# New places for several steps in the program orders of VectorE and ScalarE

## What was changed

In the attention part, VectorE has the second residual addition (unit 3) ahead of the row maximum, the statistics of stage a behind it, and the low part of the second norm (`split_xl2`) first in units 5 and 10, where it stood later in units 5 and 11. ScalarE writes the full-precision copy of that norm (`norm2_full`) right behind its high part instead of in the next unit. In the last block, the preparation of the first MoE tiles takes other units, and `rstd3(0)` on GpSimd moves up. In a MoE tile, `low_part` moves from step 2 to step 1 (the first tile keeps step 2), the routing starts at step 3 instead of 4 and stands always behind the weighting of its step, and ScalarE copies the sum (`sum_out`) at step 1 behind `prepare` instead of at step 2 ahead of it. No instruction is added or removed.

```diff
@@ -59,7 +59,8 @@
 
 
 
-PREP_AT = {9: 0, 11: 1, 15: 2}
+PREP_AT = {8: 0, 10: 1, 15: 2}
+NORM_AT = {5: (0, 0), 6: (0, 2), 11: (1, 0), 13: (1, 2)}
 
 TAIL_AT = {0: 0, 1: 1, 4: 2, 7: 3, 8: 4, 9: 5, 10: 6, 11: 7, 12: 8, 13: 9, 14: 10, 15: 11, 16: 12, 18: 13}
 TWO_CBANKS = max(TAIL_AT) // STAGES + 1
@@ -567,8 +568,6 @@
 
         @block.scalar
         def _(act):
-            N2 = [at + 1 for kind, _, _, at in C_ORDER if kind == "tx"]
-
             def copy_probs(n, u, fill):
                 h, k = u % HEADS, t_fill(n, u, fill)
                 act.wait_ge(pv_filled, k + 1)
@@ -666,23 +665,18 @@
             def mlp_item(n, kind, half, c):
                 if kind == "tx":
                     norm2(n, half)
-                    if n == BLOCKS - 1:
-                        norm2_full(n, half)
+                    norm2_full(n, half)
                 elif kind == "w1":
                     hidden(n, half, c)
                     hidden_full(n, half, c)
 
             def iteration(n, par, has_a, has_c):
                 for u in range(UNITS):
-                    if not has_a and u in (9, 13):
-                        norm3(u // 13, range(HT))
                     if u >= 3 and u % 2 == 1:
                         copy_attention(n, u // 2 - 1)
                     elif u == 1 and has_c:
                         copy_attention(n - 1, TILES - 1)
                     copy_probs(n, u, 0)
-                    if u in N2 and has_c:
-                        norm2_full(n - 1, N2.index(u))
                     if u + 1 < UNITS:
                         exps(n, par, u + 1)
                     elif has_a:
@@ -694,6 +688,9 @@
                         norm1(n + 1, u - A_T)
                     if not has_a and u in PREP_AT:
                         prepare(0, 0, PREP_AT[u])
+                    if not has_a and u in NORM_AT:
+                        g, t = NORM_AT[u]
+                        norm3(g, range(t, t + 2))
                     if has_c:
                         for kind, half, c, at in C_ORDER:
                             if at == u:
@@ -737,11 +734,11 @@
                         copy_attention(BLOCKS - 1, TILES - 1)
                     if g > 0 or p > 0:
                         hx_high(STAGES * g + p - 1)
-                    if p == 2 and g > 0:
-                        sum_out(g - 1)
                     prepared = (1 if g > 0 else 2, 3, 8)
                     if g + 1 < MTILES and p in prepared:
                         prepare(g + 1, 1 - par, prepared.index(p))
+                    if p == 1 and g > 0:
+                        sum_out(g - 1)
                     if g + 2 < MTILES and p in (4, 5):
                         norm3(g + 2, range(2 * (p - 4), 2 * (p - 4) + 2))
                     if g > 0 and p in (6, 7):
@@ -999,13 +996,14 @@
 
 
 
-            FIRST = {6: [("gather", 0)], 7: [("gather", 1)], 8: [("gather", 2)], 10: [("low", 0)],
-                     12: [("route", k) for k in range(1, 5)], 13: [("route", k) for k in range(5, 9)],
-                     14: [("end", k) for k in range(4)]}
-            AHEAD = {10: (1, 0), 11: (1, 1), 12: (1, 2), 14: (2, 0), 15: (2, 1)}
-            EARLY = {5: [("route", 3)], 6: [("route", 6)], 7: [("end", 2), ("end", 3)]}
-            NEXT = {2: [("low", 0)], 4: [("route", 1), ("route", 2)], 5: [("route", 4), ("route", 5)],
-                    6: [("route", 7), ("route", 8), ("end", 0), ("end", 1)]}
+            FIRST = {2: [("gather", 0)], 3: [("gather", 1)], 4: [("gather", 2)], 9: [("low", 0)],
+                     11: [("route", k) for k in range(1, 5)], 12: [("route", k) for k in range(5, 9)],
+                     13: [("end", k) for k in range(4)]}
+            AHEAD = {8: (1, 0), 9: (1, 1), 10: (1, 2), 14: (2, 0), 15: (2, 1)}
+            NEXT = {1: [("low", 0)], 3: [("route", 1), ("route", 2)], 4: [("route", 3), ("route", 4)],
+                    5: [("route", 5), ("route", 6)], 6: [("route", 7), ("route", 8), ("end", 0), ("end", 1)],
+                    7: [("end", 2), ("end", 3)]}
+            FIRST_NEXT = {2: NEXT[1], **{p: NEXT[p] for p in range(3, 8)}}
             LAST = {2: [0], 3: [1], 4: [2]}
 
             def tail(e):
@@ -1064,6 +1062,8 @@
 
             def iteration(n, par, has_a, has_c):
                 for u in range(UNITS):
+                    if has_c and u in (5, 10):
+                        split_xl2(n - 1, u // 10)
                     if has_a:
                         if 0 <= u - A_T + 1 < 2:
                             xnorm1(n + 1, u - A_T + 1)
@@ -1084,8 +1084,6 @@
                         if u == 4 and c % BATCH == 0 and c > 0:
                             split_w1(c // BATCH, False)
                             split_w1(c // BATCH, True)
-                        if u == 5:
-                            split_xl2(c, 0)
                         if u == 6:
                             stats2(c, 1)
                         if u == 7:
@@ -1099,15 +1097,11 @@
                         if u == 10:
                             gelu(c, 0, 3)
                         if u == 11:
-                            split_xl2(c, 1)
-                        if u == 11:
                             mlp_out(c, 0)
                         if u >= 13:
                             gelu(c, 1, u - 13)
                     if has_a and 0 <= u - A_QKV - 2 < QK:
                         qk_low(n + 1, u - A_QKV - 2)
-                    if has_a and 0 <= u - A_T + 3 < 2:
-                        stats1(n + 1, u - A_T + 3)
                     if not has_a:
                         prepare_first(u)
                     if not has_c and u in (9, 10):
@@ -1117,12 +1111,16 @@
                         nc.vector.tensor_copy(sel[:], self32).then_inc(consts_set, 1)
                     if has_c and u == UNITS - 1:
                         gelu(n - 1, 1, CHUNKS - 1)
+                    if has_c and u == 3:
+                        attention_out(n - 1, 1 - par, 1)
                     if u + 2 < UNITS:
                         maxes(n, u + 2)
                     elif has_a:
                         maxes(n + 1, u + 2 - UNITS)
-                    if has_c and u in (1, 3):
-                        attention_out(n - 1, 1 - par, u // 2)
+                    if has_c and u == 1:
+                        attention_out(n - 1, 1 - par, 0)
+                    if has_a and 0 <= u - A_T + 3 < 2:
+                        stats1(n + 1, u - A_T + 3)
                     if has_a and 0 <= u - A_T + 3 < 2:
                         var1(n + 1, u - A_T + 3)
                     if has_c and u == UNITS - 1:
@@ -1159,13 +1157,10 @@
                 par = g % 2
                 for p in range(STAGES):
                     up_mul(g, par, p)
-                    if g + 1 < MTILES:
-                        for what, k in EARLY.get(p, []):
-                            prepare(g + 1, 1 - par, what, k)
                     if p < PAIRS:
                         weigh(g, par, p)
                     if g + 1 < MTILES:
-                        for what, k in NEXT.get(p, []):
+                        for what, k in (NEXT if g > 0 else FIRST_NEXT).get(p, []):
                             prepare(g + 1, 1 - par, what, k)
                     if g > 0:
                         for part in LAST.get(p, []):
@@ -1250,9 +1245,10 @@
                 if n + 1 < BLOCKS:
                     rstd1(n + 1, 0)
                     rstd1(n + 1, 1)
+                else:
+                    rstd3(0)
                 if n > 0:
                     rstd2(n - 1, 1)
-            rstd3(0)
             rstd3(1)
             split_w2()
             for g in range(MTILES):
```

## The computation

```python
def _layer(x, ...):                       # twice
    xl = _ln(x, ln1_g, ln1_b)
    q, k, v = (xl @ wq + bq), (xl @ wk + bk), (xl @ wv + bv)
    q, k = rotary(q), rotary(k)
    probs = softmax(einsum('bqhd,bkhd->bhqk', q / sqrt(DPH), k))
    x = x + einsum('bhqk,bkhd->bqhd', probs, v) @ wo
    xl2 = _ln(x, ln2_g, ln2_b)
    hid = xl2 @ w1 + b1
    hid = hid * sigmoid(1.702 * hid)
    return x + hid @ w2
...
x = _layernorm(x + attention(x))
# routing: top 4 of sigmoid(x @ gate_w.T) + gate_b, weights normalised, times 2.5
# each expert: h = silu(x @ gate) * (x @ up); y += weight * (h @ w2_e.T); a shared expert too
x = _layernorm(x + moe(x))
```

## Baseline

| | before |
|---|---|
| median of 3 runs | 807.33 us (807.03 to 808.53) |
| profiled execution, its own time | 807.13 us |
| its span | 805.3 us |
| TensorE (PE) busy | 740.0 us, 92% |
| VectorE (DVE) busy | 539.0 us, 67% |
| ScalarE (ACT) busy | 542.5 us, 67% |
| GpSimd (POOL) busy | 167.2 us, 21% |
| share of the chain that ended last | PE 62%, DVE 18%, ACT 8%, issue 7% |

### One profiled run, no edit

How to read it: one execution, slowest core, us unless ns; L and a number is a source line. 1 busy time by engine, 2 the same in 40 slices (tenths; PEclk the granted TensorE clock), 3 DMA queues, 4 the chain that set the end, 5 groups by cost and what they waited for, 6 DMA issues and landing times.

```text
span 805.3 us, 15415 instructions
## 1 busy us (share of the span) xinstructions
PE 740.0 (92%) x5736; PEld 604.8 (75%) x5736; DVE 539.0 (67%) x1315; ACT 542.5 (67%) x1038; POOL 167.2 (21%) x208
## 2 busy tenths in 40 slices
PE   4499999999999999999999999989989998989895
PEld 2377778877887887788788778778757876777774
DVE  4466676487467649656764965766587767787675
ACT  2476687779758777875877787587556745665553
POOL 1010110010011001001100100010344446656464
PEclk9799999999999999999999999999999999999998
DMA  4906003301500420240042026000000000000000
GB/s 127 284 14 153 6 1 81 78 1 35 138 2 2 99 60 4 54 106 27 2 108 50 2 53 184 1 14 15 14 2 1 26 1 27 27 14 1 14 14 27
DMA packets 19882, 37.60 MB, mean 47 GB/s; under 512 B 3040, under 2 KB 3680, under 8 KB 19680
## 3 DMA queue, kind: packets, MB, share of 16 engines
q1 hardware_dynamic: 19808, 36.61, 17.5%
HBM read 9.34 MB, written 2.10 MB: 14 GB/s over the span
## 4 chain that ended last, share of the span: by engine, by line
PE 62%; DVE 18%; ACT 8%; issue 7%; DMA 2%; POOL 1%; SPq 1%; DVEq 0%; ACTq 0%; POOLq 0%
PE sc L324 10%; PE mcb L407 7%; PE sc L478 7%; PE ob L347 7%; PE tb L336 6%; PE ob L336 5%; PE tb L347 4%; PE mcb L401 4%; DVE x L816 3%; PE mab L368 3%; DVE pt L947 2%; ACT prob L583 2%; DVE nmax L760 2%; DVE pt L954 1%; PE mab L372 1%
## 5 line engine op out<-in xcount | busy, mean ns | idle before, releaser
L760 DVE TENSOR_REDUCE nmax<-sc 128x1 f32<-128x1024 f32 x128 | 156.4, 1222 | 137.5 <-PE sc L324 137.3
L324 PE MATMUL sc<-kst,qst 128*128 128x512 f32 x512 | 151.3, 418 | 10.3 <-DMA qst<-parts 10.3
L583 ACT ACTIVATE prob<-sc,nmax 128x1024 f32<-128x1024 f32 x128 | 144.4, 1128 | 17.1 <-DVE nmax L760 17.1
L575 ACT COPY pt<-ob 128x512 f32<-128x512 f32 x128 | 76.2, 595 | 55.6 <-PE ob L336 55.4
L324 PEld LDWEIGHTS sc<-kst,qst 128*128 128x128 f32 x512 | 87.9, 192 | 22.1 <-DMA qst<-parts 10.5
L1205 POOL TENSOR_SCALAR ve<-mv 128x4 f32<-128x4 f32 x32 | 10.1, 317 | 450.9 <-DVE mv L829 380.8
L575 ACT COPY pt<-tb 128x512 f32<-128x512 f32 x128 | 75.8, 592 | 16.7 <-PE tb L336 16.7
L336 PE MATMUL tb<-ident,prob 128*128 128x128 f32 x512 | 80.0, 279 | 3.4 <-ACT prob L583 2.2
L336 PE MATMUL ob<-ident,prob 128*128 128x128 f32 x512 | 79.0, 277 | 3.5 <-ACT att L589 2.6
L478 PE MATMUL sc<-kst,qst 128*128 128x512 f32 x256 | 80.1, 394 | 0.0
L1236 POOL TENSOR_TENSOR qst<-pt,qst 128x512 fp32r<-128x512 f32 x47 | 61.8, 1315 | 77.8 <-ACT qst L725 77.5
(11 more groups left out here) (153 smaller groups left out, 1329.8 us busy)
## 6 DMA issues: line engine op xcount, KB each, us to landing
qst<-parts SPq DMA_DIRECT2D x64, 256.0 KB, 4.7
kst<-parts SPq DMA_DIRECT2D x64, 128.0 KB, 2.3
xn<-x_in SPq DMA_DIRECT2D x8, 256.0 KB, 2.7
out<-pt SPq DMA_DIRECT2D x8, 256.0 KB, 2.0
x<-x_in SPq DMA_DIRECT2D x3, 512.0 KB, 5.9
cw<-c_w SPq DMA_DIRECT2D x2, 515.0 KB, 5.1
tab<-tables SPq DMA_DIRECT2D x1, 1024.0 KB, 8.1
tab<-moe_w SPq DMA_DIRECT2D x2, 512.0 KB, 5.6
```

The source lines that it names most:

```text
L324: last = nc.tensor.matmul(sc[h][:, kh * HALF:(kh + 1) * HALF], qst[par][h][:, low, qt * P:(qt + 1) * P], kst[par][h][:, kh * HALF:(kh + 1) ...
L575: nc.scalar.copy(ptile(n, u // HEADS)[:, h, 4 * fill:4 * fill + 4, :], pvbank(k)[:].rearrange("p (k c) -> p k c", c=P)).then_inc(pv_draine ...
L583: nc.scalar.activation(prob[h][:], sc[h][:], ACT.Exp, bias=nmax[:, u % 4:u % 4 + 1], accum_out=rowsum[:, par, u:u + 1]).then_inc(exp_done, 1)
L760: nc.vector.tensor_reduce(nmax[:, u % 4:u % 4 + 1], sc[h][:], AX.X, ALU.max, negate=True).then_inc(max_done, 1)
```

## A guess before measuring

The prediction took the kernel as bound by TensorE, busy 92% over most of its span. It summed 807.3 - 9 + 4 - 1.5 - 0.5 = 800.3 us and said 801, range 796.5 to 805.5.

## On the chip

Slower: a run takes 0.97% more time than it did.

| | before | after |
|---|---|---|
| median | 807.69 us (4 runs, 807.03 to 808.53) | 815.22 us (4 runs, 814.85 to 817.11) |
| ratio | | 1.0097, 95% interval 1.0079 to 1.0116 |
| profiled execution, its own time | 807.13 us | 817.11 us |
| its span | 805.3 us | 815.3 us |
| PE, DVE, ACT busy | 740.0, 539.0, 542.5 us | 747.4, 543.1, 542.5 us |

The account below looks back on a forecast made before the run.

Parts of the forecast that it names:

- The MoE low part, a step earlier: MoE: VectorE writes the low part a step earlier, so TensorE's wait of 1.6 us a tile goes nearly whole: minus 9 us.
- The price of the later routing: MoE: the last two routing steps stand behind a weighting, and row statistics delay a multiplication; 0.68 us in six tiles: plus 4 us.
- The last block's preparation: Last block: spreading out its preparation of the MoE was taken to gain 0.5 us.
- The residual addition ahead of the row maximum: Attention: most of TensorE's 6.7 us wait returns as another wait; 0.15 to 0.3 us gained in seven blocks: minus 1.5 us.
- lands in the same stretch: Attention: said of the earlier second copy of the normalised half, placing it where the next transposes' start is limited; no size given.
- The other side: Strongest way to a slower kernel: delayed maximum in attention plus late routing in MoE, about 809.5 us; slower had chance 0.07.
- the delayed maximum: Attention: the later row maximum costs 1 us more than the addition's wait returns in each of seven blocks: plus 7 us.
- its last term: The minus 5 us closing the sum for a slower kernel; the prediction ties it to no place.

## Review

### Why the kernel became slower, and which step of the prediction failed

**The main cause.** VectorE's low part of the second norm, second half, was put at the head of unit 10. There it waits for a full-precision copy that ScalarE has not finished (VectorE stood idle 1.62 us for it in one block), and the drain of a projection bank stands behind it in VectorE's program. TensorE waits 1.19 us for that drain in each of six blocks, and a block without a fall of the clock takes 71.17 us in place of 69.74. Moved alone into the kernel before, this operation (with its copy) made it 8.3 us slower, 816.58 against 808.33 us; with it alone put back in the changed kernel, the median fell from 815.22 to 809.81 us, and at equal mean granted clock (0.986) one run took 806.88 against 815.24 us, 8.4 us less. The earlier copy without the earlier low part cost nothing (804.51 us, against 805.62 with both in their old places). The Trainium skill, "TensorE: Matmul & The Clock Gate", section "Architectural detail: the array is 16× 32×32, not 1× 128×128", says that ScalarE and VectorE work strictly first in, first out; the trace agrees, with 1.62 us of VectorE's idle time ahead of an operation that could wait, while one that could not stood behind it.

**The MoE low part, a step earlier, saves TensorE's 9.5 us of waiting, minus 9 us: right.** Moved alone with the copy of the sum it took 10.2 us off (798.02 against 808.23 us), and a tile shrank from 25.45 to 23.74 us.

**The price of the later routing, 4 us: too small.** With all attention orders as before, the MoE part and the last block's preparation gave 3.4 us (804.91 against 808.33) instead of 10.2, so 6.8 us were paid back. The predicted term, one weighting of 0.68 us ahead of the last routing steps, is there: in late tiles the wait grew from 0.86 to 1.49 us, over the span from 4.2 to 7.5. Missing was a chain over a third engine: row statistics behind the routing on VectorE, a reciprocal root on GpSimd behind them, and behind that a low part that TensorE needs, 0.26 to 0.46 us late in four tiles (1.3 us in all). The rest lies in the first tiles, where one wait for a weighting became 1.5 us long, and the last block, and was not taken apart.

**The last block's preparation, minus 0.5 us: not settled.** With the attention as before, the stretch from that block's start to the first MoE multiplication took 69.72 us instead of 69.97, but the first tile then took 0.9 us longer (35.79 against 34.90), and no run separates this preparation from the routing.

**The residual addition ahead of the row maximum gives almost nothing: right in its mechanism, though not even the small gain showed.** The prediction followed the maximum to the exponential, to the copy that frees the bank, and to TensorE's next transposes, and put their start 0.15 to 0.3 us earlier, minus 1.5 us in all. In the trace they start 0.11 us earlier in a block. With the MoE part changed, adding this move and that of the statistics changed the time from 804.91 to 805.62 us, and the runs of the two overlap. TensorE's wait of 6.7 us for the addition came back under another name, as 7.8 us for the copy that frees the bank. (Set against the times of before, the maximum ended at 313.4 us, near the forecast 313.5, though 311.8 plus the addition's 2.25 us is 314.1: the statistics of 0.87 us, which moved behind the maximum, make up for it, and the prediction doesn't say so.)

**The step that failed** is one sentence without a price: that the earlier second copy of the normalised half "lands in the same stretch". The sum has no term for it, nor for the norm's low part at the head of units 5 and 10; measured are 8.3 us for the second half, and 2 to 5 for the first. Two things hang on that copy. The low part that reads it was moved to the head of its unit, in units 5 and 10, and nothing was asked about what stands behind it; in unit 10 that is the main cause above. And in unit 5 (the profile shows no idle time of VectorE ahead of the low part there) ScalarE's two copies of the norm (0.67 us from start to start) stand ahead of a 0.28 us copy that frees a bank. TensorE then waits 1.05 and 0.79 us within 2.5 us, and behind such pairs its granted clock fell from 1.00 to 0.50 for 3.4 us: three times in the profiled execution of the changed kernel, twice in that of the kernel with the second low part back. The second wait costs nothing by itself, since one of about 0.45 us for the low part goes: a block with the pair and no fall takes 69.72 us, one without the second wait 69.76. Putting the first half's copy and low part back as well took the kernel from 809.81 to 804.51 us. That the pair of waits brings the clock down is an inference: five falls stand behind 14 such pairs, and none in the 14 blocks that have the first wait alone. No run set the clock by itself, and none had the 0.79 us wait without the other. The Trainium skill, "TensorE: Matmul & The Clock Gate", section "A second HAM failure mode: psum-queue depth-cycling", describes the clock falling where TensorE idles briefly and often between groups of matmuls; the trace agrees in so far as TensorE was busy for 0.55, 0.40 and 0.23 us in the three microseconds ahead of a fall.

**The other side.** The prediction named the delayed maximum, at 1 us a block, as the strongest way to a slower kernel. That was the wrong suspect: the row maximum's delay was neutral when it came alone, though its 1.05 us wait is one half of the pair in unit 5, and the main loss came from an operation that waited at the head of a queue. The chance of 0.07 for slower rested on having followed the addition but not the low part. The sum given for that side, 807.3 - 9 + 9 + 7 - 5, makes 809.3 and not 809.5, and nothing is named for its last term.

In sum, predicted were -9 + 4 - 1.5 - 0.5 = -7 us. Measured by parts: the MoE low part and the sum -10.2, the rest of the MoE part with the last block +6.8, the addition about +0.7, the norm's low part ahead in unit 10 +8.3. That leaves about 2 of the 7.5 us by which the medians differ for the first half's copy and low part; undone in another kernel of the series they were worth 5.3. The parts need not add up, since the falls of the clock differ from run to run.

### What to carry to other kernels

When an operation moves ahead in an in-order engine's program, ask two questions: when is its own input ready, and who waits for what now stands behind it. In this kernel an operation whose input comes from another engine late in a stage belonged behind the drains that TensorE needs in that stage, however early it could be consumed. And follow a delayed result through every engine's queue, GpSimd's too, until it meets TensorE; a wait that is taken away counts only as far as the next limit.

### What the runs showed of the hardware

Short waits near each other seem able to cost more than their sum. Where TensorE had only a wait of 1.05 us (1.54 in the last block) in a unit, none of 14 blocks had a half-clock stretch; with a wait of 0.79 us ending 1.4 us later, 5 of 14 had one, and each cost its block 1.6 us. That the second wait is the reason is inferred, not shown. A single wait of 1.95 us in the MoE was followed by one in one execution; the same wait, 1.94 us, was not in that of the kernel before. It varies from run to run: with both waits (and the second low part in unit 11) the kernel spread over 5.3 us in eight runs (806.88 to 812.22, mean granted clock 0.986 to 0.977), without the second wait over 1.5 us in five (804.28 to 805.80, 0.990 to 0.986).
